# Matmul operands on 512-byte multiples, and routed rows that carry their own table entry

### Which function is being tuned?

```python
def layer(x):
    xn = (x - mean(x)) / sqrt(var(x) + 1e-5)
    # linear attention, 16 heads of 16
    q, k = elu(xn @ Wq + bq) + 1, elu(xn @ Wk + bk) + 1
    v = xn @ Wv + bv
    kv = einsum('bkhd,bkhm->bhdm', k, v)
    attn = einsum('bqhd,bhdm->bqhm', q, kv) / maximum(einsum('bqhd,bkhd->bqh', q, k), 1e-6)
    # feed-forward: a shared part, and two of the four experts of the better group
    shared = swiglu(xn @ w_in.T) @ w_out.T
    g = softmax(xn @ wg.T + gb)                      # 2 groups
    p = softmax(xn @ we.T + eb, within the better group) * max(g)
    w_se = the two largest of p, zero elsewhere
    h = swiglu(xn @ w1.T)                            # one h for all experts
    routed = sum(h * w_se[:, e:e+1] @ w2[e].T for e in range(8))
    return x + attn @ Wo + bo + shared + routed
```

### What was edited?

Buffers of SBUF are declared in another order, with a margin of 384 bytes ahead of them, the key and value weights split into two buffers, and padding columns in two, so that the matmul operands begin at multiples of 512 bytes. The hidden rows of a batch get one buffer `hrow` of their own, whose rows hold 512 numbers of `h` and four words behind them: the token, the two weights and a zero. One scatter writes all 516 words, and `tab_d`, its fills, its scatters and their semaphores are gone. The rows behind each class's last are now written as zeros with the token N in word 512. The key weights are loaded by SyncE's queue, after two tiles of x, and no longer by ScalarE's. GpSimd computes the second batch's `rstd` after the low half of the first part of `w_exp`.

```diff
--- before.py
+++ after.py
@@ -34,6 +34,7 @@
     SENT = NCLS * CAP
     ROWS = SENT + P
     H1 = 512
+    HR = H1 + 4
     W1 = 2 * 1024
     UNIT = E * HC * D // B
     KS = 7
@@ -41,8 +42,7 @@
     WARM = 64
 
 
-    h_d = nc.dram_tensor("h_d", (ROWS, H1), f32, kind="Internal").ap()
-    tab_d = nc.dram_tensor("tab_d", (ROWS, 4), i32, kind="Internal").ap()
+    h_d = nc.dram_tensor("h_d", (ROWS, HR), f32, kind="Internal").ap()
     xn_d = nc.dram_tensor("xn_d", (S, D), f32, kind="Internal").ap()
 
     ctx = ExitStack()
@@ -58,7 +58,10 @@
             return sb(name + "_hi", shape, f32r), sb(name + "_lo", shape, f32r)
 
         KL = D + 10
-        wkv_hi, wkv_lo = pair("wkv", [P, DC, KL + D])
+        LINE = 512
+        CONSTS = 128
+        sb("margin", [P, (LINE - CONSTS) // 4], f32)
+        wv_hi, wv_lo = pair("wv", [P, DC, D])
         wq_hi, wq_lo = pair("wq", [P, DC, D])
         win_hi, win_lo = pair("win", [P, DC, 1024])
         wout_hi, wout_lo = pair("wout", [P, HC, D])
@@ -71,16 +74,20 @@
         xn = xt
         xnT_hi, xnT_lo = pair("xnT", [P, DC, S])
         kb = sb("kb", [P, TB, D], f32)
-        expt = sb("expt", [P, 2, 512], f32)
         relut = sb("relut", [P, 2, 512], f32)
-        phik = sb("phik", [P, TB, D], f32)
-        v = sb("v", [P, TB, DC, QG, HP + 1], f32)
         qn = kb[:, :, :].rearrange("p t n -> p (t n)").rearrange("p (c s) -> p c s", c=DC)
         phiq = sb("phiq", [P, DC, S], f32)
         qn_hi, qn_lo = pair("qn", [P, DC, S])
         gated = sb("gated", [P, 2, S], f32)
         h_hi, h_lo = pair("h", [P, HC, S])
         m_hi, m_lo = pair("m", [P, DC, D])
+
+        spread = sb("spread", [P, DC, P], f32r)
+        kvT = sb("kvT", [P, DC, P], f32)
+        wk_hi, wk_lo = pair("wk", [P, DC, D + 32])
+        hrow = sb("hrow", [P, TB, H1 + 32], f32)
+        expt = hrow[:, 2:4, 0:H1]
+        v = sb("v", [P, TB, DC, QG, HP + 1], f32)
 
         NROW = 16 + 4 * NSLOT
         stay = sb("stay", [P, P + 3 * HP + DC * 32 + NROW + 11], f32)
...
@@ -147,16 +151,18 @@
         experts_i = info_i[:, 0:2 * NT].rearrange("p (t n) -> p t n", n=2)
         at_i = info_i[:, 2 * NT:3 * NT]
         ends = wstage[0:1, 4 * NT:4 * NT + NSLOT].bitcast(i32)
-        zeros = wstage[:, 512:1024]
+        tails = wstage[:, 1024 - HR:1024]
         tab = wstage[:, 0:4 * NT].bitcast(i32).rearrange("p (n w) -> p n w", w=4)
         cur = sb("cur", [P, 2, TB, 4], i32)
         idx_cur = sb("idx_cur", [P, 2, TB], i32)
 
-        hs = [phik[:, 0:2, :].rearrange("p t d -> p (t d)"), phik[:, 2:4, :].rearrange("p t d -> p (t d)"),
-              expt[:, 0, :], expt[:, 1, :]]
+        hs = [hrow[:, t, 0:H1] for t in range(TB)]
+
+        def phik(t):
+            return hrow[:, t // 2, (t % 2) * D:(t % 2 + 1) * D]
 
         xn_blocks = xt[:, :, :].rearrange("p t d -> p (t d)").rearrange("p (b c k) -> p b c k", c=DC, k=32)
-        xT = phik[:, :, :].rearrange("p t d -> p (t d)").rearrange("p (c s) -> p c s", c=DC)
+        xT = hrow[:, 0:DC, 0:S]
 
         hb = [xt[:, 0:2, :].rearrange("p t d -> p (t d)"), xt[:, 2:4, :].rearrange("p t d -> p (t d)"),
               kb[:, 0:2, :].rearrange("p t d -> p (t d)"), kb[:, 2:4, :].rearrange("p t d -> p (t d)")]
...
@@ -320,9 +323,9 @@
 
 
         stage_kv = [
-            (by_chunk(flat(kb)[:, 0:DC * D], D), w_k, wkv_hi[:, :, 0:D], wkv_lo[:, :, 0:D]),
-            (wrt_f, w_rt, wkv_hi[:, :, D:KL], wkv_lo[:, :, D:KL]),
-            (by_chunk(flat(kb)[:, DC * D:2 * DC * D], D), w_v, wkv_hi[:, :, KL:KL + D], wkv_lo[:, :, KL:KL + D]),
+            (by_chunk(flat(kb)[:, 0:DC * D], D), w_k, wk_hi[:, :, 0:D], wk_lo[:, :, 0:D]),
+            (wrt_f, w_rt, wk_hi[:, :, D:KL], wk_lo[:, :, D:KL]),
+            (by_chunk(flat(kb)[:, DC * D:2 * DC * D], D), w_v, wv_hi[:, :, :], wv_lo[:, :, :]),
         ]
         stage_q = [(by_chunk(expt[:, 0, :], D), w_q, wq_hi[:, :, :], wq_lo[:, :, :])]
         stage_in = [
@@ -362,6 +365,7 @@
             def loads(done, pairs, stage):
                 for to, of in [(buf, of) for buf, of, _, _ in stage] + pairs:
                     sp.dma_start(to, of).then_inc(done, 16)
+            loads(kv_w_ld, [], stage_kv[0:1])
             sp.dma_start(stay[:, :], c_stay).then_inc(stay_ld, 16)
             loads(q_w_ld, [], stage_q)
             loads(c_ld, [(bkl[:, :], b_kl), (bq[:, :], b_q)], [])
@@ -372,11 +376,6 @@
             for n in range(2):
                 loads(w1_ld[n], [], stage_w1[n:n + 1])
             loads(out_w_ld, [(bo, b_o), (wo[:, :, :], w_o)], [])
-
-            sp.wait_ge(fill_set, 2)
-            for c in range(NCLS):
-                sp.dma_start(tab_d[c * CAP:(c + 1) * CAP, :].rearrange("(p n) w -> p n w", p=P), fill[:, :, :]).then_inc(fill_st, 16)
-            sp.dma_start(tab_d[SENT:ROWS, :], fill[:, 0, :]).then_inc(fill_st, 16)
 
             def next_rows(b):
                 wait_apart(sp, xn_rdy, TB + b + 1)
@@ -414,7 +413,7 @@
 
             rounds(sp, load, B)
 
-            sp.wait_ge(zero_set, 1)
+            sp.wait_ge(zero_set, 3)
             sp.wait_ge(ends_rdy, 1)
             for n in range(NCLS + 1):
                 if n < NCLS:
@@ -424,13 +423,11 @@
                     tail = bass.ds(end, P)
                 else:
                     tail = slice(SENT, ROWS)
-                sp.dma_start(h_d[tail, :], zeros).then_inc(zero_st, 16)
+                sp.dma_start(h_d[tail, :], tails).then_inc(zero_st, 16)
 
             sp.wait_ge(wexp_split, B)
             sp.wait_ge(infoi_rdy, 1)
             sp.wait_ge(zero_st, 16 * (NCLS + 1))
-            sp.wait_ge(fill_st, 16 * (NCLS + 1))
-            sp.wait_ge(row_st, 16 * TB * B)
             sp.wait_ge(hs_st, 16 * TB * B)
             sp.wait_ge(xT_rdy, 2 * (B - 1))
 
@@ -445,7 +442,7 @@
                     wait_apart(sp, tr_done, TB * q + t - 3)
                     pieces(sp, at, t, 0)
                     sp.dma_start(tab[:, bass.ds(q * TB + t, 1), :].rearrange("p t w -> p (t w)"),
-                                 tab_d[bass.ds(at, P), :]).then_inc(tab_ld, 16)
+                                 h_d[bass.ds(at, P), H1:HR].bitcast(i32)).then_inc(tab_ld, 16)
 
             tiles_in(0)
             sp.wait_ge(base_rdy, DC * B)
...
@@ -501,7 +498,7 @@
                         if t == 0:
                             pe.wait_ge(tlo, DC * b + c + 1)
                         mm = mm3(pe, bank[t][:, 0:KL], x_hi[:, c, :], x_lo[:, c, :],
-                                 wkv_hi[:, c, 0:KL], wkv_lo[:, c, 0:KL], c == 0, c == DC - 1)
+                                 wk_hi[:, c, 0:KL], wk_lo[:, c, 0:KL], c == 0, c == DC - 1)
                     mm.then_inc(k_done, 1)
                     if first_row(b) and t == 0:
                         pe.wait_ge(w_split, 2)
@@ -509,7 +506,7 @@
                         pe.wait_ge(kb_rdy, TB * b + 1)
                     for c in range(DC):
                         mm = mm3(pe, bank[7 if t < 2 else 0][:, (t % 2) * D:(t % 2 + 1) * D], x_hi[:, c, :], x_lo[:, c, :],
-                                 wkv_hi[:, c, KL:KL + D], wkv_lo[:, c, KL:KL + D], t % 2 == 0 and c == 0, c == DC - 1, True)
+                                 wv_hi[:, c, :], wv_lo[:, c, :], t % 2 == 0 and c == 0, c == DC - 1, True)
                     if t % 2 == 1:
                         mm.then_inc(v_done, 1)
 
...
@@ -777,7 +774,7 @@
 
             for t in (1, 3):
                 act.dma_start(xt[:, t, :], x[0, t * P:(t + 1) * P, :]).then_inc(x0_ld[t], 16)
-            for buf, of, _, _ in stage_kv:
+            for buf, of, _, _ in stage_kv[1:3]:
                 act.dma_start(buf, of).then_inc(kv_w_ld, 16)
             act.wait_ge(kv_w_ld, 16 * 3)
             high_parts(stage_kv)
...
@@ -954,7 +951,6 @@
 
             def table_rows(b):
 
-                wait(dve, row_st, 16 * TB * b)
                 wait(dve, hs_st, 16 * TB * b)
                 dve.wait_ge(rank_rd, b + 1)
                 wts = rows[:, :, :].bitcast(f32)
...
@@ -1216,8 +1212,6 @@
 
         @block.gpsimd
         def _(pool):
-            pool.memset(fill[:, :, 1:4], 0).then_inc(fill_set, 1)
-            pool.memset(fill[:, :, 0:1], N).then_inc(fill_set, 1)
             pool.memset(mhalf[:, :], -0.5).then_inc(pool_set, 1)
             pool.memset(rows[:, :, 3:4], 0).then_inc(pool_set, 1)
             pool.wait_ge(pool_set, 2)
@@ -1264,29 +1258,19 @@
                     split(b, b * UNIT + W1, UNIT)
                 if last:
                     pool.wait_ge(wexp_split, B)
-                    pool.memset(zeros, 0.0).then_inc(zero_set, 1)
+                    pool.memset(tails[:, 0:H1], 0.0).then_inc(zero_set, 1)
+                    pool.memset(tails[:, H1:H1 + 1].bitcast(i32), N).then_inc(zero_set, 1)
+                    pool.memset(tails[:, H1 + 1:HR], 0.0).then_inc(zero_set, 1)
                 low(0, HC * b, hhi_rdy, hlo_rdy)
                 low(1, HC * b + 1, hhi_rdy, hlo_rdy)
 
-                if first_row(b):
-                    pool.wait_ge(fill_st, 16 * (NCLS + 1))
-
```

(34 more changed lines are left out.)

### What does the profiler show before the change?

One profiled execution on the slowest core, in us unless ns is written; L12 is line 12 of the kernel. 1 busy time (PEld: TensorE's weight loads), 2 busy tenths in 40 slices (PEclk: granted clock), 3 DMA queues, 4 the chain that ended last, 5 costly groups with the idle time before them and its releaser, 6 DMA issues. The chain is left out here.

```text
span 923.6 us, 22859 instructions
## 1 busy us (share of the span) xinstructions
PE 904.0 (98%) x6982; PEld 815.9 (88%) x6983; DVE 698.7 (76%) x1816; ACT 367.6 (40%) x605; POOL 469.7 (51%) x550
## 2 busy tenths in 40 slices
PE   8899999999999999999999999999999999999995
PEld 7698988889898989888898989898889999999995
DVE  6988777787869687777878686877686777777773
ACT  5544534453535445344535354453431222222220
POOL 3756462635445364626354453544351666655564
PEclk9999999999999999999999999999999999999998
DMA  9432414131323324141323233241155777787760
GB/s 282 127 100 85 134 48 125 69 102 69 107 88 100 120 71 127 46 125 69 102 72 105 85 101 125 57 136 46 59 194 145 141 141 139 147 149 137 136 127 1
DMA packets 145912, 100.21 MB, mean 109 GB/s; under 512 B 55520, under 2 KB 136928, under 8 KB 145888
## 3 DMA queue, kind: packets, MB, share of 16 engines
q1 hardware_dynamic: 105312, 63.81, 23.9%
q0 software_dynamic: 17968, 25.32, 12.4%
q10 hardware_dynamic: 22608, 10.77, 4.2%
HBM read 53.29 MB, written 48.00 MB: 110 GB/s over the span
## 5 line engine op out<-in xcount | busy, mean ns | idle before, releaser
L347 PE MATMUL bank<-wexp_hi,xnT_hi 128*128 (+1 forms) x560 | 188.0, 336 | 1.8 <-DVE xnT_lo L1153 1.6
L349 PE MATMUL bank<-wexp_hi,xnT_lo 128*128 (+1 forms) x560 | 186.0, 332 | 0.0
L348 PE MATMUL bank<-wexp_lo,xnT_hi 128*128 (+1 forms) x560 | 185.8, 332 | 0.0
L1233 POOL TENSOR_TENSOR h_lo<-gated,h_hi 128x256 fp32r<-128x256 f32 x128 | 93.9, 760 | 83.6 <-ACT h_hi L712 83.3
L347 PEld LDWEIGHTS bank<-wexp_hi,xnT_hi 128*128 128x128 f32 x560 | 106.3, 190 | 14.9 <-issue 4.7
L349 PEld LDWEIGHTS bank<-wexp_hi,xnT_lo 128*128 128x128 f32 x560 | 106.4, 190 | 10.2
L348 PEld LDWEIGHTS bank<-wexp_lo,xnT_hi 128*128 128x128 f32 x560 | 106.5, 190 | 9.5
L1257 POOL TENSOR_TENSOR res<-res,bo_t 128x256 f32<-128x256 f32 x64 | 47.0, 764 | 113.7 <-DMA res<-x 113.7
L347 PE MATMUL bank<-xnT_hi,win_hi 128*128 128x512 f32 x256 | 101.9, 398 | 0.0
L348 PE MATMUL bank<-xnT_lo,win_hi 128*128 128x512 f32 x256 | 100.0, 391 | 0.0
L349 PE MATMUL bank<-xnT_hi,win_lo 128*128 128x512 f32 x256 | 100.0, 391 | 0.0
(11 more groups left out here) (194 smaller groups left out, 2423.2 us busy)
## 6 DMA issues: line engine op xcount, KB each, us to landing
res<-x SPq DMA_DIRECT2D x16, 512.0 KB, 3.6
out<-res SPq DMA_DIRECT2D x16, 512.0 KB, 3.0
xt<-x SPq DMA_DIRECT2D x15, 512.0 KB, 3.5
xn_d<-xt SPq DMA_DIRECT2D x15, 512.0 KB, 4.8
xt<-xn_d SPq DMA_DIRECT2D x60, 128.0 KB, 3.1
xt<-h_d SPq DMA_DIRECT2D x76, 64.0 KB
xt<-h_d ACTq DMA_DIRECT2D x76, 64.0 KB
kb<-h_d SPq DMA_DIRECT2D x76, 64.0 KB
```

The lines of the kernel that those rows point to most:

```text
L347: e.matmul(to, w_hi, m_hi_, start=first_, stop=False, skip_group_check=free)
L348: e.matmul(to, w_hi, m_lo_, start=False, stop=False, skip_group_check=free)
L349: return e.matmul(to, w_lo, m_hi_, start=False, stop=last_, skip_group_check=free)
L1233: ins = pool.tensor_tensor(h_lo[:, j, cols], gated[:, j % 2, cols], h_hi[:, j, cols].bitcast(f32), ALU.subtract)
```

### What were the times without the change?

| | |
|---|---|
| time, median of 3 | 925.65 us (925.24 to 927.51) |
| time of the profiled execution | 925.4 us, its span 923.6 us |
| TensorE busy | 904.0 us (98%), 6982 matmuls |
| VectorE busy | 698.7 us (76%) |
| ScalarE busy | 367.6 us (40%) |
| GpSimd busy | 469.7 us (51%) |
| mean granted TensorE clock | 0.994 |
| data moved | 100.21 MB, mean 109 GB/s |

### What did the forecast say?

The prediction took TensorE to bound the kernel nearly everywhere. From 925.65 us it took 2 for addresses, 1.5 for the start and 0.3 for the routed rows, about 922 us, with 911 to 927 as the range.

### Did it help?

Change in run time: -0.37%.

The changed kernel took 922.55 us, the median of 6 runs (921.95 to 923.25), against 925.76 us for the kernel before (925.15 to 927.51, 6 runs). The ratio is 0.9963, with a 95% interval of 0.9952 to 0.9974: 3.2 us faster. Its profiled execution took 922.05 us with a span of 920.2 us; TensorE was busy for 903.5 us (98%), GpSimd for 403.9 us (44%).

A forecast was written before the change was run, and what follows sets the result against it.

The forecast's parts named there:

- the aligned addresses: Matmul operands off 512-byte multiples today: 0 to 1 ns on each of about 7,000 matmuls, 0 to 7 us, likeliest 2.
- an earlier start: Before the first key matmul: value weights land up to 1 us sooner, TensorE's gap shrinks by about that; 1 to 2 us.
- folding the table into the rows: Routed rows: four of eight scatters a batch and table fills go; nothing on the path, at most a few tenths at hand-over.
- reading slack from a mean: Middle stretch: GpSimd is busy only 26.57 of 52.00 us, so taking scatters off it gives nothing on the path.
- The low-clock stretch was to shrink too: At the start, from 12.27 us, steps are 0.21 us in place of 0.12; if this stretch shrinks, another 1 us saved.
- The route to a slower kernel: Expert stage: reads at a 2,064-byte stride make DMA engines the bound; 5% of some 190 us, about 935 us.

### Why the prediction came out right in its total and wrong in its steps

The prediction had 922 us: 2 us from the aligned addresses, 1.5 us from an earlier start and 0.3 us from folding the table into the rows. 922.55 us was measured. The total held by luck, because a term that was far too small and one that came out as a loss cancelled.

- **The main cause of the gain is the table's scatters and fills, and the prediction gave them almost nothing.** It argued that GpSimd is busy for half of the middle stretch and so has slack, and allowed a few tenths at the hand-over to the experts. With the table alone put back into the changed kernel it took 924.98 us, 2.4 to 2.8 us more than the changed kernel's 922.55 and 922.22 us (2.2 to 3.3 us by the ratios to the kernel before). The step that failed is reading slack from a mean. GpSimd has slack over a batch, but its four additional scatters stood just ahead of `h_lo`, the product on which TensorE waits. In the kernel before the eight scatters ended just as `h_lo` began, even in a middle batch, where it cost nothing yet; in the fifteenth batch one of them, the 114th indirect DMA of the execution, began 2.7 us late, and TensorE stood for 1.2 us, where the changed kernel stands for none. The traces with the table put back and without it put 1.5 us on the fifteenth batch, 1.6 us on the first two batches, 1.3 us on the hand-over to the experts and 0.6 us on the end of the span, where GpSimd's drain takes 4.68 and not 4.03 us. The sign of it was in the waits of the kernel before: 1.4 us for `h_lo`.
- **The aligned operands were to gain 2 us, and cost more than they gained.** The prediction saw that no row showed a price of the old addresses, and put one in all the same. Some matmuls did get faster: the 24 value matmuls of a batch went from 2.887 to 2.840 us, which makes 0.6 us of the twelve middle batches' total gain of 0.6 us, and with the value weights, there the streamed operand, 320 bytes past a 512-byte multiple they took 2.883 us again. Others got slower: the expert tiles whose weights come from `h` take 2.88 us, and 2.85 us before and with the old offsets put back, 1.3 us over the stage. Those weights used to lie 128 bytes further past a 512-byte multiple than the streamed operand; with all operands on the multiple, that offset was gone. With `h` moved by 128 and `xnT` by 256 bytes alone, the kernel took 920.22 us against 922.22 us for the changed one beside it.
- **The start was sized about right, but half of the term did not come.** The value weights were to land up to 1 us sooner and TensorE's gap to shrink by that. ScalarE began its first cast behind them 0.55 us sooner (8.01 and 8.56 us), and the first key matmul came forward by the same 0.55 us. TensorE's gap just ahead of it did shrink by 1.1 us, from 2.74 to 1.66 us, but 1.5 us of waiting for the constants `stay` came in ahead of it, as their load now stands behind that of the key weights. With the key weights' load back on ScalarE's queue the first key matmul started at 11.17 us again, and the kernel took 923.45 us. The low-clock stretch was to shrink too, for another 1 us. It did not: the granted clock was 0.50, the 1.2 GHz level, for 3.4 us in both profiles, only a little sooner in the changed one.
- **The route to a slower kernel was real and too small.** Rows at a stride of 2,064 bytes cost the queues 1.12 times the time per byte. The DMA share of the expert stage went from 0.72 to 0.74; the first eight tiles took 0.4 to 1.0 us longer, and the steady tiles did not wait. The expert stage was taken to last some 190 us; it lasts 215 us, so the 5% of that route would have been 11 us and not 9.
- **What stays open.** Why the 114th indirect DMA is late is not shown, nor whether the fills or the scatters cost the 1.6 us of the first two batches. The low-clock stretch leaves the parts' prices uncertain by up to 1.3 us. For the table the traces add up to 5.0 us, less 0.8 us in the expert stage, and the medians say 2.4 to 2.8; the trace with the table back lacked the stretch, which takes 1.3 us off its span, and how often the timed executions had it is not known. Among executions with a mean granted clock of 0.995 to 0.996 the medians are 925.12 us with the table (5 executions) and 922.44 us without it (8), again 2.7 us. The price of the addresses is read from the traces; in the times the intervals of the ratios overlap.

### What carries over to other kernels?

A mean busy share does not clear an engine: look at what stands in its queue just ahead of the product that the bottleneck waits for, and take short instructions away from there first. A scatter of 128 rows held GpSimd for 0.96 us whether its rows had 16 or 2,064 bytes, so folding a small one into a large one saves the whole of it. Move operands to other addresses only when a row shows a step that varies with them, and measure matmul by matmul: here "aligned" was faster for the value matmuls and slower for the expert tiles, and a batch's total hid both. When a total comes out as forecast, cut both traces at the same instructions before believing the terms.

### What did the runs show that was not expected?

- The distance of matmul starts depends a little on how the two operands in SBUF lie to each other. Over the 24 matmuls of an expert tile it is 2.88 / 24 = 120 ns with both at the same place against 512 bytes, or 256 bytes apart, and 2.85 / 24 = 119 ns with the weights 128 bytes further. The Trainium skill, "TensorE: Matmul & The Clock Gate", section "Step-by-step: what each phase is for", says that streamed operand and weights have separate read ports, so that loading the next weights takes no read bandwidth from a running matmul. In the traces the steps still change with the lay of the two operands, by this 1% in the expert tiles and by up to 2% in the value matmuls; apart from that they agree.
- A stretch of 3.4 us at half clock follows the first matmuls in some executions and not in others. The windows of 12 to 14 us (PEclk is the third number from the end), first of the changed kernel, then of the one with the old addresses, which differs from it only in offsets:

```profile
12.00:14.00 2.00, 2.00 (x11) 2.00 (x11) 1.38 (x8) 1.63 (x2) 0.00 (x0) 0.50 1.08 419
```

```profile
12.00:14.00 2.00, 2.00 (x18) 2.00 (x18) 1.37 (x8) 1.27 (x3) 0.84 (x3) 1.00 1.04 400
```

- From the first key to the first query matmul that makes 7.56 us or 6.30 us. Five of eight traces have the stretch, the two of the changed kernel among them; 1.3 us of a median can hang on it, as much as most parts of this change are worth. When the changed kernel was timed again, its two executions with the highest mean granted clock, 0.997 and 0.998, took 920.33 and 920.35 us, and the other four, at 0.995 and 0.996, 922.08 to 923.53 us. Between its warm-up and the first key matmul TensorE stood idle for 2.6 to 3.2 us in the five traces with the stretch and for 1.4 to 2.6 us in the three without, and its 64 warm-up matmuls took 5.3 to 5.8 us in the five and 6.4 to 6.5 us in the three. Which of it decides is not shown.
- From the last matmul to the end of the span it is 9.5 to 9.6 us in both traces with a table and 8.9 us in all six without. The difference is GpSimd's drain behind its last scatter, 4.68 us in the former and 4.03 us in the latter. The former had issued 203 indirect DMAs by then and the latter 139; that the time goes with their number is likely and not shown.
- The 114th indirect DMA of an execution starts late in all eight traces. With a table it stands in the fifteenth batch and starts 4.2 us after the 113th, where the same scatter of the other batches starts 1.5 to 1.6 us after the one before. Without a table it stands in the expert stage and starts 1.6 us after the wait ahead of it ends, where the tiles around it take 0.8 us. The profile puts the idle time down to VectorE's product or to nothing; the product had been ready. So a change in the number of scatters also moves this delay, and where it lands decides whether it costs anything.
